# One table of PSUM banks for all products, a down product in eight pieces, and new queue orders in an attention and expert layer

## The diff under test

All eight banks form one pool. A table, BANKS, gives the bank of each product of each batch in TensorE's order, one digit for each head of A and B, one for each other product, and one for all pieces of a down product. The wait before a write is derived from the table. The down product is done in eight pieces, one for each expert, that add up in one bank for both halves of the tokens; a matmul of zeros over all 512 columns opens the bank, and a piece waits for its expert's hidden values alone. The weights of the first batch's gate and down products are waited for chunk by chunk. All five orders are new; two long strings are shown only where they start and end.

```diff
 SP_ORDER = """
-    xres0 w0.0 xload1 w0.1-2 qP0 w0.3 kP0 xload2 w0.4-5 stack0 qP1 w0.6 kP1 xload3 w0.7-8 stack1 qP2 kP2 w0.9-10
+    xres0 w0.0 xload1 w0.1-2 xload2 w0.3 qP0 w0.4 kP0 w0.5 xload3 w0.6 stack0 qP1 kP1 w0.7-8 xload4 stack1
...
 DVE_ORDER = """
-    ln0 w0.0 nx0 w0.1 xS0 w0.2 qS0 ln1 kS0 w0.3 nx1 w0.4 xS1 w0.5 qS1 kS1 ln2 w0.6 nx2 w0.7 xS2 am0.0-1 w0.8
-    am0.2 qS2 am0.3 kS2 ln3 am0.4 w0.9-10 am0.5 nx3 am0.6-7 am1.0-2 w0.11 am1.3 ln4 am1.4 w0.12 am1.5-6 w0.13
+    ln0 w0.0 nx0 w0.1 xS0 w0.2 ln1 qS0 nx1 w0.3 kS0 w0.4 ln2 xS1 w0.5 nx2 w0.6 qS1 kS1 ln3 xS2 w0.7-8 nx3
+    am0.0-7 ln4 qS2 kS2 w0.9-10 nx4 w0.11 am1.0-7 w0.12 ln5 o0.0-3 nx5 o0.4-7 xS3 w0.13-14 ln6 oS0 qS3 o1.0 res0
...
 PE_ORDER = """
-    xT0 q0 k0 v0 xT1 q1 k1 v1 xT2 q2 k2 A0.0-7 A1.0 mT0 A1.1-7 B0.0-1 PV0.0 B0.2 mT1 PV0.1 B0.3 PV0.2 B0.4 PV0.3
-    B0.5 PV0.4 B0.6 PV0.5 B0.7 PV0.6-7 B1.0 v2 xT3 B1.1 PV1.0 oT0 q3 B1.2 A2.0 k3 A2.1 B1.3 PV1.1 A2.2 PV1.2
+    xT0 q0 k0 v0 xT1 q1 k1 v1 xT2 q2 k2 xT3 A0.0-7 mT0 xT4 A1.0-7 B0.0-2 PV0.0-2 B0.3-4 mT1 PV0.3 B0.5-6 PV0.4
+    B0.7 PV0.5-7 v2 xT5 B1.0 oT0 q3 PV1.0 wo0 B1.1 A2.0 k3 A2.1 PV1.1 A2.2-3 x2T0 A2.4 B1.2 A2.5 PV1.2 A2.6 rt0
...
-    PV7.6 sb6.2 gu6.0-1 PV7.7 sb6.3 gu6.2-3 oT7 gu6.4 wo7 gu6.5-7 x2T7 rt7 lt7 dn6.0-1 sT7 sb7.0-2 gu7.0-1 sb7.3
-    gu7.2-7 dn7.0-1
+    B7.1 x2T6 B7.2-3 PV7.1-2 rt6 PV7.3 B7.4-5 lt6 B7.6 PV7.4-5 dn5.0-1 PV7.6 B7.7 dn5.2-3 sT6 PV7.7 sb6.0
+    gu6.0-1 dn5.4-5 sb6.1 gu6.2-3 dn5.6-7 oT7 sb6.2 gu6.4 wo7 gu6.5 sb6.3 gu6.6-7 x2T7 dn6.0-2 rt7 dn6.3 lt7
+    dn6.4-7 sT7 sb7.0 gu7.0-1 sb7.1 gu7.2-3 sb7.2 gu7.4-5 sb7.3 gu7.6-7 dn7.0-7
...
+BANKS = """
+    01234567 01234567 04567045 67045670 41257041 25704125 70412570 41250412 75410275 41027351 02731052 71027103
...
-PER = {"A": 8, "B": 8, "PV": 8, "dn": 2, "gu": 8, "sb": 4}
+PER = {"gu": 8, "sb": 4}
...
-def shared_banks():
-    order = [u for u in units(PE_ORDER) if u[0] in SHARED]
-    bank = {u: n % 2 for n, u in enumerate(order)}
-    before = {u: order[n - 2] for n, u in enumerate(order) if n >= 2}
+def deal():
+    digits = iter(int(c) for c in BANKS if not c.isspace())
+    bank, before, last = {}, {}, {}
+    for stage, b, k in units(PE_ORDER):
+        if stage == "dn" and k:
+            bank[stage, b, k] = bank[stage, b, 0]
+            continue
+        for n in (2 * k, 2 * k + 1) if stage in ("A", "B") else (k,):
+            user = bank[stage, b, n] = next(digits)
+            if user in last:
+                before[stage, b, n] = last[user]
+            last[user] = stage, b, n
     return bank, before
...
-        SA = [pb(f"SA{n}") for n in range(2)]
-        SB = [pb(f"SB{n}") for n in range(2)]
-        PO = [pb(f"PO{n}") for n in range(2)]
-        X = [pb(f"X{n}") for n in range(2)]
+        banks = [pb(f"bank{n}") for n in range(8)]
...
                 if stage == "hs":
                     act.wait_ge(hid_done, at(b, NE, k + 1))
-                    wait(act, ready["dn"], at(b, TT))
+                    wait(act, ready["dn"], at(b, NE, k + 1 - NE))
...
                 if stage == "hl":
...
-                    wait(pool, ready["dn"], at(b, TT))
+                    wait(pool, ready["dn"], at(b, NE, k + 1 - NE))
...
                 if stage == "dx":
-                    bank = x_bank("dn", b, k)
-                    dve.wait_ge(ready["dn"], at(b, TT, k + 1))
+                    bank = bank_of("dn", b)
+                    dve.wait_ge(ready["dn"], at(b, NE, NE))
...
+            def wait_until_free(stage, b, k):
+                if (stage, b, k) not in BEFORE:
+                    return
+                s, b, k = BEFORE[stage, b, k]
+                if s == "A":
+                    pe.wait_ge(a_max, at(b, NH, k + 1))
+                elif s == "B":
+                    pe.wait_ge(exp_done, at(b, NH, k + 1))
+                elif s == "PV":
+                    pe.wait_ge(pv_drained, at(b, 8, k + 1))
+                elif s in ("q", "k"):
+                    pe.wait_ge(rest_done, at(b, 2, 1 if s == "q" else 2))
+                elif s == "wo":
+                    pe.wait_ge(x1_done, at(b, TT, TT))
+                elif s == "dn":
+                    pe.wait_ge(drained["dn"], at(b, TT, TT))
+                else:
+                    pe.wait_ge(drained[s], at(b, PER.get(s, 1), k + 1))
...
                 if stage == "A":
...
                     for h in (2 * k, 2 * k + 1):
-                        if h >= 2 or b > 0:
-                            pe.wait_ge(a_max, at(b, NH, h - 1))
-                        bank = SA[h % 2]
+                        wait_until_free("A", b, h)
+                        bank = bank_of("A", b, h)
...
                 if stage == "gu":
-                    if b == 0 and k == 0:
-                        pe.wait_ge(lo_split, N_GU)
+                    if b == 0:
+                        pe.wait_ge(lo_split, N_WO + k + 1)
...
                 if stage == "dn":
+                    if b == 0 and k == 0:
+                        pe.wait_ge(sel_loaded, 16)
                     if b == 0:
-                        pe.wait_ge(lo_split, N_DN)
-                    pe.wait_ge(hid_lo, at(b, NE, NE))
-                    last = three_products(bank[:, 0:H], lambda a, e: (hid_h, hid_l)[a][:, e, P * k:P * (k + 1)],
-                                          lambda a, e: (wdn_h, wdn_l)[a][:, e, :], range(NE), True, True)
+                        pe.wait_ge(lo_split, N_GU + k // 2 + 1)
+                    if k == 0:
+                        pe.matmul(bank[:, :], sel[0:1, 1, :], sel[0:1, 2:6, :].rearrange("r e n -> r (e n)"),
+                                  start=True, stop=False)
+                    pe.wait_ge(hid_lo, at(b, NE, k + 1))
+                    for t in range(TT):
+                        last = three_products(bank[:, H * t:H * (t + 1)],
+                                              lambda a, e: (hid_h, hid_l)[a][:, e, P * t:P * (t + 1)],
+                                              lambda a, e: (wdn_h, wdn_l)[a][:, e, :], (k,), False,
+                                              k == NE - 1 and t == TT - 1)
                     last.then_inc(ready["dn"], 1)
```

More of the change, by code:

```diff
@@ L70 @@
+    w0.9-10 mS0 qP2 kP2 xload5 w0.11-12 mS1 xload6 stack2 qP3 xres1 kP3 mS2 stack3 xload7 qP4 xres2 kP4 stack4
+    mS3 dx0.0-1 qP5 xres3 kP5 stack5 mS4 qP6 dx1.0-1 xres4 kP6 stack6 mS5 qP7 dx2.0-1 xres5 kP7 stack7 mS6
+    dx3.0-1 xres6 mS7 dx4.0-1 xres7 dx5.0-1 dx6.0-1 dx7.0-1
 """
 ACT_ORDER = """
-    w0.0-1 xS0 w0.2 qS0 kS0 w0.3 vS0 w0.4 xS1 w0.5 qS1 kS1 w0.6 vS1 w0.7 xS2 w0.8 qS2 kS2 w0.9-10 mS0 w0.11-14
-    ex0.0-2 mS1 ex0.3-7 ex1.0 vS2 xS3 ex1.1 oS0 qS3 ex1.2 kS3 ex1.3-7 x2S0 vS3 mS2 oS1 xS4 lS0 qS4 top0 kS4
@@ L74 @@
[L74 to L83, removed]
@@ L84 @@
-    th5.5 ex7.2 hs5.5 th5.6 ex7.3 th5.7 x2S6 hs5.6-7 ex7.4 lS6 ex7.5 top6 ex7.6 sS6 ex7.7 bS6.0-2 th6.0-1 hs6.0
-    bS6.3 hs6.1 th6.2-3 oS7 hs6.2-3 th6.4 hs6.4 th6.5-6 hs6.5 th6.7 x2S7 hs6.6-7 lS7 top7 sS7 bS7.0-2 th7.0-1
-    bS7.3 hs7.0-1 th7.2-3 hs7.2 th7.4 hs7.3 th7.5 hs7.4 th7.6 hs7.5 th7.7 hs7.6-7
+    w0.0-1 xS0 w0.2 qS0 w0.3 kS0 w0.4 vS0 xS1 w0.5-6 kS1 qS1 vS1 xS2 w0.7-8 kS2 qS2 w0.9-10 mS0 w0.11-12 ex0.0-2
+    w0.13-14 ex0.3-4 mS1 ex0.5-7 xS3 vS2 ex1.0 oS0 qS3 ex1.1 kS3 x2S0 ex1.2 lS0 ex1.3-5 top0 ex1.6 mS2 ex1.7 sS0
@@ new lines @@
+    xS4 bS0.0 vS3 th0.0-1 bS0.1 th0.2 hs0.0 qS4 hs0.1 th0.3 oS1 bS0.2 th0.4 hs0.2-3 th0.5 hs0.4 ex2.0 bS0.3
+    hs0.5 th0.6-7 hs0.6 ex2.1 hs0.7 x2S1 ex2.2 kS4 lS1 ex2.3-6 mS3 ex2.7 xS5 top1 vS4 oS2 qS5 sS1 bS1.0 th1.0-1
+    bS1.1 hs1.0 th1.2 hs1.1 th1.3 bS1.2 hs1.2 th1.4 hs1.3 th1.5 ex3.0 hs1.4 bS1.3 hs1.5 th1.6-7 hs1.6 ex3.1
+    hs1.7 x2S2 ex3.2 kS5 lS2 ex3.3-6 mS4 top2 ex3.7 sS2 xS6 bS2.0 vS5 th2.0-1 qS6 hs2.0-1 bS2.1 th2.2-3 hs2.2
+    oS3 bS2.2 hs2.3 th2.4 hs2.4 th2.5 ex4.0 bS2.3 th2.6-7 hs2.5-6 ex4.1 hs2.7 x2S3 ex4.2 kS6 lS3 ex4.3-6 mS5
@@ new lines @@
+    top3 ex4.7 sS3 xS7 bS3.0 vS6 th3.0-1 qS7 hs3.0-1 bS3.1 th3.2-3 hs3.2 oS4 bS3.2 hs3.3 th3.4 hs3.4 th3.5 ex5.0
+    bS3.3 th3.6-7 hs3.5-6 ex5.1 hs3.7 x2S4 ex5.2 kS7 lS4 ex5.3-6 mS6 top4 ex5.7 sS4 bS4.0 th4.0-1 hs4.0 bS4.1
+    hs4.1 th4.2-3 hs4.2-3 vS7 oS5 th4.4-5 bS4.2 ex6.0 hs4.4 bS4.3 hs4.5 th4.6-7 hs4.6 ex6.1 x2S5 ex6.2 lS5 ex6.3
+    hs4.7 ex6.4-6 mS7 top5 ex6.7 sS5 bS5.0 th5.0-1 bS5.1 hs5.0 th5.2 hs5.1 th5.3 oS6 hs5.2-3 bS5.2 th5.4-5 hs5.4
+    ex7.0 hs5.5 bS5.3 th5.6-7 hs5.6 ex7.1 x2S6 ex7.2 hs5.7 ex7.3 lS6 ex7.4-6 top6 ex7.7 sS6 bS6.0 th6.0-1 hs6.0
@@ L87 @@
+    bS6.1 hs6.1 th6.2-3 hs6.2 oS7 bS6.2 hs6.3 th6.4 hs6.4 th6.5 bS6.3 th6.6 hs6.5 th6.7 x2S7 hs6.6-7 lS7 top7
+    sS7 bS7.0 th7.0 hs7.0 th7.1 bS7.1 th7.2 hs7.1 th7.3 bS7.2 hs7.2 th7.4 hs7.3 th7.5 bS7.3 hs7.4 th7.6 hs7.5
+    th7.7 hs7.6-7
 """
 POOL_ORDER = """
-    z0.0-1 ln0 qP0 kP0 ln1 qP1 kP1 ln2 qP2 kP2 ln3 ms0 ln4 ms1 qP3 ln5 kP3 res0 ms2 qP4 top0 kP4 res1 ln6 hp0.0
-    hl0.0 hp0.1 hl0.1 hp0.2 ms3 hl0.2 hp0.3 hl0.3 hp0.4 hl0.4 hp0.5 hl0.5 hp0.6 hl0.6 hp0.7 hl0.7 qP5 top1 hp1.0
```

(85 more changed lines are left out.)

41 lines of the change are left out of this document (7 added, 34 removed), and 5 rows, old and new, of the table BANKS.

## The program it belongs to

```python
scores = einsum('bhsd,bhjkd->bhsjk', q, kb) * SCALE
scores = where(diag_mask, -inf, scores)             # k > q inside the diagonal block
w = softmax(scores) * include                       # include: block of k <= block of q
out = einsum('bhsjk,bhjkd->bhsd', w, vb) / (sum(w) + 1e-6)
...
probs = softmax(hs @ router_gate.T); topk_scores, topk_idx = top_k(probs, 2)   # renormalised to 1
for e in range(8): inter += where(m_e, x, 0) @ expert_gate_up[e]
h = up * silu(gate)
for e in range(8): out_rows += where(m_e, h, 0) @ expert_down[e]
...
x = x + attn(layernorm(x)); x = x + ffn(layernorm(x))
```

## Where the time went without the edit

| | before |
|---|---|
| device time, median of 3 runs (lowest to highest) | 478.05 us (475.59 to 488.76) |
| the profiled execution: its own time, its span | 479.83 us, 478.0 us |
| TensorE matmuls busy (share of the span) | 418.3 us (88%) |
| TensorE weight loads busy | 389.3 us (81%) |
| VectorE busy | 320.6 us (67%) |
| ScalarE busy | 183.8 us (38%) |
| GpSimd busy | 166.9 us (35%) |
| granted TensorE clock, mean | 0.925 |
| matmuls | 3616 |

### Its profile

How to read it: one execution, slowest core, us unless ns; L and a number is a source line. 1 busy time by engine, 2 the same in 40 slices (tenths; PEclk the granted TensorE clock), 3 DMA queues, 4 the chain that set the end, 5 groups by cost and what they waited for, 6 DMA issues and landing times. The chain is left out here.

```text
span 478.0 us, 10033 instructions
## 1 busy us (share of the span) xinstructions
PE 418.3 (88%) x3616; PEld 389.3 (81%) x3616; DVE 320.6 (67%) x872; ACT 183.8 (38%) x409; POOL 166.9 (35%) x274
## 2 busy tenths in 40 slices
...
GB/s 177 156 179 160 147 194 52 94 101 74 134 70 57 36 132 29 51 95 126 13 12 57 58 145 21 55 34 131 61 23 1 57 0 24 23 2 1 23 0 23
DMA packets 30380, 33.81 MB, mean 71 GB/s; under 512 B 2596, under 2 KB 25124, under 8 KB 30140
## 3 DMA queue, kind: packets, MB, share of 16 engines
...
## 5 line engine op out<-in xcount | busy, mean ns | idle before, releaser
L792 PE MATMUL PO<-VB,PT 128*128 128x68 f32 x768 | 96.6, 277 | 0.7 <-DVE oblk L605 0.7
L792 PEld LDWEIGHTS PO<-VB,PT 128*128 128x128 f32 x768 | 91.9, 194 | 2.3 <-issue 2.1
L528 POOL TENSOR_TENSOR hid<-gsil,ups 128x256 f32<-128x256 f32 x64 | 47.1, 737 | 108.0 <-DVE ups L684 107.0
L594 DVE TENSOR_REDUCE nmax<-SA 128x12 f32<-128x384 f32 x128 | 65.2, 550 | 26.8 <-PE SA L756 26.4
L700 PE MATMUL X<-x_h,wgu_h 128*128 128x256 f32 x256 | 77.2, 302 | 1.8 <-DVE ups L684 1.7
L426 ACT ACTIVATE PT<-SB 128x384 f32<-128x384 f32 x128 | 56.1, 489 | 55.7 <-PE PO L792 28.1
L700 PE MATMUL X<-x_l,wgu_h 128*128 128x256 f32 x256 | 73.0, 285 | 0.0
L700 PE MATMUL X<-x_h,wgu_l 128*128 128x256 f32 x256 | 72.8, 285 | 0.0
L753 PE MATMUL SA<-KS,QS 96*128 96x256 bf16 x128 | 39.5, 309 | 21.5 <-DMA KS<-parts_d 14.3
L605 DVE TENSOR_TENSOR oblk<-PO,linv 128x192 f32<-128x192 f32 x128 | 54.6, 505 | 2.2
L534 POOL TENSOR_TENSOR hid_l<-hid,hid_h 128x256 fp32r<-128x256 f32 x64 | 46.5, 736 | 22.4 <-ACT hid_h L458 22.2
...
## 6 DMA issues: line engine op xcount, KB each, us to landing
...
```

The source lines that it names most:

```text
L528: nc.gpsimd.tensor_tensor(hid[k % 2][:, :], gsil[k % 2][:, :], ups[k % 2][:, :], ALU.mult)\
L594: nc.vector.tensor_reduce(nmax[:, 0:NC_, h], SA[h % 2][:, 0:SC] .rearrange("p (c s) -> p c s", s=BS), AX.X, ALU.max, negate=True)\
L792: last = pe.matmul(o[:, dst:dst + PW], PT[k % 2][:, n, src:src + P], v[:, t, 2 * k + n, :], start=True, stop=True)
```

## On the chip

The changed kernel takes 447.31 us (median of 4 runs, 445.71 to 449.41) against 478.88 us for the kernel before (475.59 to 488.76): a ratio of 0.937, 95% interval 0.929 to 0.944. The ratios in this document compare the undisturbed runs of both kernels, and since the kernel before scatters widely its ratio can differ a little from that of the medians.

What follows compares the result with a forecast made beforehand. TensorE was taken to bound the middle, leaving idle time at the ends to win. Terms of 4 us (start), 5 and 2 (end) and 3 (middle) sum to 14 us, 478 to 464; range 446 to 480 us in 8 of 10.

Steps and rivals of the forecast that it cites:

- The middle: Six batches between the two ends: the coarser order and free banks may save half a microsecond each, 3 us.
- The start: Before the transposes of batches 1 and 2: earlier normalisation wins back waits, partly lost at the first scores; 4 us.
- The end: Last down product: 42 of 48 matmuls run before the last low part of the hidden values is there; 5 us.
- The pieces elsewhere: Last 28 us: interleaving batch 6's down product and batch 7's gate products fills some other waits; 2 us.
- More banks cannot shorten the work: TensorE's matmuls mid-kernel: the change leaves every product and adds eight short opening matmuls, so that work gets no shorter.
- The way to lose it: Eight batches: late operands of down pieces or bunched scores stop TensorE 2 us each, 16 us, back to about 480.

## Review

### Why the prediction had the direction right and the size wrong

The prediction was 464 us, 14 us less than before; measured are 447.3 us, 31 us less. The main cause of the measured outcome: TensorE no longer stops in the middle of the kernel. There 15 of the 30 us by which the profiled executions differ were won, 12 of them idle time. The largest part of it is the wait, at the first scores of each batch, for the load of that batch's keys and queries, which fell from 10.4 to 3.1 us in the middle. With these loads left out from batch 2 on, the kernel before took 465.3 us instead of 479.2 and the changed kernel 443.4 instead of 447.3, so that the loads make 8 to 10 us of the gain. With the loads of three batches held back to 8 us ahead of where their scores needed them, the changed kernel took 469.2 us against 449.1 with a shorter hold. The start gave 11 us and the end 4.4; of the 30 us in all, 19.5 are idle time and 10.9 busy time, the latter mostly clock.

- **The middle: 3 us predicted, 15 measured. This is the step that failed.** It said that TensorE bounds the middle, from one stretch (48.97 of 50 us busy between 150 and 200 us, clock 1.00), looked for idle time at the two ends only, and gave the six batches between half a microsecond each. That stretch was full, but its neighbours were not: between 120 and 140 us TensorE was busy for 15.0 of 20 us at a clock of 0.83, between 220 and 240 us for 17.8 at 0.74, and between 96 and 433 us it was idle for 15.9 us. The list of waits, with six waits for stack loads in that time (10.4 us), was at hand and stayed out of the sum, and so did the clock, which fell at two of them. The new order put 26 us instead of 12 between the issue of batch 5's load and its scores. Most of the other 5.4 us of waits in the middle went too; which part of the change removed them was not isolated.
- **The start: 4 us predicted, 11 measured.** The normalisation of batches 1 and 2 does come earlier, as predicted, and the new start alone, in the kernel before, led by 6.2 us at 48 us and by 5.9 us at 96 us; it took 474.6 us beside 479.2. The expected loss at the first scores came as well: in the changed kernel TensorE waited 2.6 us for the first stack. The sum counted waits alone, but of the 11 us only 3 are idle time; 8 are busy time, with a mean clock of 0.86 instead of 0.77 in the start. The 5 us beyond that run belong to parts of the change that were not run alone.
- **The end: 5 us predicted, 5.2 measured, in part by luck.** From the last low part of the hidden values to the end it took 10.9 us before and 5.7 us after. But the 5 us stood for 42 of the last product's 48 matmuls running before that part is there; 27 did, worth 3.2 us at 0.12 us each. Another 2.5 us are clock: before, the 48 matmuls took not 5.8 us, as counted from rows at full clock, but 8.3, since the clock was 0.50 for the first 5.3 us after the wait. (What follows the last matmul took 0.5 us longer than before.) With only that product in pieces in the kernel before, the trace shows 5.8 us behind the low part as well, while the times did not resolve it.
- **The pieces elsewhere: 2 us predicted for the last 28 us, nothing of their own for the middle.** The stretch from 433 us to the end became 4.4 us shorter, less than the 5.2 us after the last low part, so those 2 us did not come. But with the down product whole again the changed kernel took 469.8 us, by the ratios 17 us more than with the pieces. In its order they stand where TensorE would wait for the experts' scores: those waits rose from 2.7 to 7.8 us without them. The 17 us overlap with the terms above and do not add to them; how the most of them arise is open.
- **More banks cannot shorten the work: right as far as it was tried.** All eight banks dealt to the old order took 484.9 us, 1.4% slower. What banks do is allow the order: by the trace the transposes of batch 5 are written at 82.6 us and their first product starts at 167.7 us, and so hold a bank for some 85 us, which two banks taken in turn would not allow. That the new order needs more than two was read from this, not tried.
- **The way to lose it, 16 us for scores that stand where operands come late, was real:** with three loads held back, waits of 14.4 us cost the changed kernel 20 us. The change itself went the other way and moved the scores away from their loads.

The Trainium skill's page "TensorE: Matmul & The Clock Gate" (Part 1) says that TensorE's clock has two levels, 1.2 and 2.4 GHz, that the lower one is where it rests, and that activity lifts it. The traces agree, with a granted clock of 0.50 for the ten microseconds after the first wait for a held-back load and 1.00 later; the waits therefore cost more than their own length, 20 us for 14.4.

The Trainium skill's page "DMA: Bandwidth & Descriptors" (Rules for kernel authors) advises to issue a transfer early, compute, and wait on it late. Here both kernels issue the load at the same event, and the gain came from the second half: with the load of batch 5 held back, 14.8 us ahead of its scores was enough and 8.0 us was not.
